# Vision tower block on eight cores: two kinds of copies in attention made by ScalarE instead of VectorE

## The chip, the cores and the metric

The program runs on the 8 cores of one Trainium2 chip, the same instructions on each. No core sends anything to another. The metric is the time of one execution in microseconds of device time, that of the slowest core. The kernel before takes 795.72 us (median of 2 runs, 795.45 and 796.0).

## The reference

The kernel computes a tower for 32 images of 1025 tokens with 64 features. Its last layer is the one that the change touches: causal attention with 4 query heads and 2 key/value heads of 16 features, then a mixture of 8 experts. Shortened:

```
q = (h @ wq.T).reshape(B, T, 4, 16).transpose(0, 2, 1, 3)     # k, v: 2 heads, repeated to 4
q, k = rotate(q), rotate(k)
scores = jnp.einsum('bhtd,bhsd->bhts', q, k) / jnp.sqrt(16.)
scores = jnp.where(causal, scores, -1e30)
att = jax.nn.softmax(scores, axis=-1)
y = jnp.einsum('bhts,bhsd->bhtd', att, v)
x = x + y @ wo.T
```

## The kernel before

Each core holds its own 4 images (BO) on 128 partitions. `front_phase` does the layers ahead, some 350 us; `back_phase` does this last layer: normalization, projections, attention, experts. In it the engines run blocks of code of their own, in the order in which it is written, and are tied by semaphores that count.

Attention of an image runs through transposed scores, in three query groups (NTC = 3, of TC = 342 queries each). A group q meets 3, 6 or 9 blocks of 128 keys, so an image has NPC = 18 pieces. For each piece, TensorE makes two steps "s" (`score`, lines 1546 and 1549: scores of two heads and the causal mask into one of the two PSUM slots `ps`), ScalarE takes each through the exponential (line 1639, `prob`), and TensorE adds the values weighed with them, step "w" (`weigh`, line 1563), into `av`. The values have a column of ones, so `av` holds the sums of the exponentials too.

When the last piece of a group is weighed (p in `ends`: 2, 8, 17), the group is finished. VectorE copies `av` from PSUM to `yv` (line 1717, at the step "w" that ended it), which lets TensorE make the denominators by a matrix product out of `yv`, step "d" (line 1572, back into `av`). ScalarE takes their logarithm (line 1628, `lden`) and its negative exponential (line 1632, `rec`); VectorE multiplies, step "r" (line 1722); GpSimd finishes `yn`; TensorE projects it, step "o" (line 1205) into a slot `ps`, and VectorE adds it to the residual (line 1218). "d" stands two pieces after the group's last one in the order, "r" three and "o" five.

The maxima which the exponentials are taken against are found ahead. TensorE computes plain scores of a unit of the next image, step "m" (`top_unit`, lines 1497 and 1500) into one of the two half slots `mp`, and VectorE reduces each to row maxima (`reduce`, line 1658, 47 units an image). After a group's last unit VectorE joins them (step "j", lines 1666 to 1679) to `nm`. Then TensorE turns `nm` (step "t", `turn`, line 1507, three transposes into a slot `ps`), VectorE copies the turned 8 x 342 values to `nmT` (`copy_turned`, line 1688), and SP sends them by two DMAs into two rows of `q_stack` (line 1282), where the next scores of that group read them. The first two groups of the first image are turned ahead of the loop, in `before()`, through `av` in place of `ps`.

`steps` writes the list ORDER of such steps for an image, and all engines walk the same list, each doing what is its own. Slots of `ps` are handed out in the order of "s", "t" and "o": `slot_free(n)` on TensorE waits until what used slot n - 2 is done, for an "s" its exponential, for a "t" the count `nm_copied`, for an "o" the residual's addition. `mp` has the same rule with `reduced`. In the last image no maxima are left to find, and the order is filled with the router's steps (TAIL_WORK: square6, var6, logits, choose, `we`), which VectorE does in 26 small operations.

Under ScalarE's block, ahead of the images, stands a wait for all stores of the projections' parts (`stored`), since `prob` lies where they were. Then the expert stage runs, limited by TensorE, in a fixed order (lines 1779, 1798).

Of the kernel before, what the change touches and what calls it, by code (L numbers as in the profile page):

```python
# [912 lines left out]
def back_phase(nc, P, A, H3, XO, HN, cst, E, parts_d, out_d, out_stored):  # L913
# [6 lines left out]
    with ExitStack() as c:  # L920
# [109 lines left out]
        def steps(i):  # L1030
# [19 lines left out]
            for p in range(NPC):  # L1050
                for z, step in enumerate((("s", 2 * p), ("s", 2 * p + 1), ("w", p - 1))):
                    out += [step] + tops.get(3 * p + z, [])
                for q in range(NTC):
                    if p == ends[q - 1] + 2 if q else p == 1:
                        out.append(("d", q - 1))
                    if p == ends[q - 1] + 3 if q else p == 2:
                        out.append(("r", q - 1))
                    if p == ends[q - 1] + 5 if q else p == 4:
                        out.append(("o", q - 1))
                out += TAIL_WORK.get(p, []) if last else []  # L1060
            if last:
                out += [("w", NPC - 1), ("d", NTC - 1), ("we", 1), ("r", NTC - 1)]
# [10 lines left out]
        def absent(i, kind, what):  # L1073

            return i == 0 and kind in "wdro" and what < 0
# [169 lines left out]
        with nc.Block() as block:  # L1245
# [368 lines left out]
            def _(act):  # L1614
# [3 lines left out]

                def image(i):
                    n = BASE[i]  # L1620
                    for kind, u in ORDER[i]:
                        if absent(i, kind, u):
                            continue
                        if kind == "d":
# [26 lines left out]
            def _(dve):  # L1651
# [32 lines left out]
                def copy_turned(slot, x, q):  # L1684
                    dve.wait_ge(nm_turned, NTC * x + q + 1)
                    if x:
                        dve.wait_ge(tops_in[q], TOPS_IN * x)
                    nc.vector.tensor_copy(nmT[q][:], slot[0:2 * NH, 0:TC]).then_inc(nm_copied, 1)

                def before():  # L1690
                    for q in range(2):
# [3 lines left out]
                        copy_turned(av[q], 0, q)  # L1695

                def image(i):
                    n = BASE[i]
                    for kind, what in ORDER[i]:
# [8 lines left out]
                        elif kind == "t":  # L1708
                            copy_turned(slot[:, 0, :], *what)
                        elif kind == "w" and what % NPC in ends:  # L1710
                            q = pieces[what][0] if what >= 0 else -1
                            x = (NTC * i + q) % 2

                            dve.wait_ge(summed, NPC * i + what + 1)
                            if NTC * i + q >= 2:
                                dve.wait_ge(y_normed, NTC * i + q - 1)
                            nc.vector.tensor_copy(yv[x], av[x][:, 0:TC]).then_inc(y_copied, 1)
# [370 lines left out]
```

## Time and profile before

The profiled execution took 800.35 us; its slowest core (core 4) has a span of 798.5 us from the first to the last instruction. The stage of the change lies from 441 to 634 us of it.

| | kernel before |
|---|---|
| median of the runs | 795.72 us |
| profiled execution, its slowest core's span | 800.35 us, 798.5 us |
| spans of the eight cores | 786.3 to 798.5 us |
| TensorE busy (of the span) | 695.2 us (87%) |
| VectorE busy | 550.0 us (69%) |
| ScalarE busy | 396.8 us (50%) |
| GpSimd busy | 150.5 us (19%) |
| reductions of line 1658 | 188, 108.3 us busy, 606 ns each |
| exponentials of line 1639 | 144, 82.0 us busy, 595 ns each |

How to read it: PE is TensorE's matrix product and PEld its weight load, DVE is VectorE, ACT ScalarE, POOL GpSimd, SP the queue that issues DMAs. The arrow in "prob<-pair" reads "written from". "pair" is the name of all four double banks of PSUM, whatever they serve as (`ps`, `mp`, `av`). What stands in brackets or behind "<-" after an idle time is what ended it. PE's ends are modelled, and successive products overlap by some tens of ns up to 0.2 us in the rows.

### The profile page before, as it was taken

To read this page: it belongs to the slowest core of one execution; us is meant where nothing else is said; L and a number is where in the kernel's file an instruction comes from. 1 tells how busy PE (TensorE), PEld (TensorE's weight loads), DVE (VectorE), ACT (ScalarE), POOL (GpSimd) and SP (SyncE) were. 2 spreads that over 40 slices of the span, in tenths; PEclk is the share of its full clock that TensorE was granted. 3 is DMA by queue.
4 is the path that set the end of the run, shared out by engine and by line. 5 is a ranking of instruction groups with operands and counts; after the bars stand their busy time and mean duration, and the time that the engine had idled before them with its cause. 6 is when DMAs were issued, how large, how long until landed. Compare 5 with 4: busy or idle time off the path is not lost. (4 is left out here: it accounts for less than half of the span.)

```text
span 798.5 us, 20199 instructions; the slowest of 8 cores (786.3 to 798.5 us)
## 1 busy us (share of the span) xinstructions
PE 695.2 (87%) x8414; PEld 400.3 (50%) x8414; DVE 550.0 (69%) x1043; ACT 396.8 (50%) x671; POOL 150.5 (19%) x128
## 2 busy tenths in 40 slices
PE   5988887989999996995765899899999779899998
PEld 4754442647775652443544445444444345455554
DVE  1466765875577953653668688777863769988887
ACT  2444334237887886675531344454537544333332
POOL 0000553840001330004066011211204300000000
PEclk9998998999999997998885799998989899999999
DMA  7530000000005530004167040300000000000000
GB/s 198 135 111 1 2 2 1 2 1 3 3 9 164 170 95 1 2 2 116 78 106 131 2 62 1 61 2 1 2 1 1 2 1 3 15 3 16 2 16 15
DMA packets 18682, 30.69 MB, mean 38 GB/s; under 512 B 6078, under 2 KB 7872, under 8 KB 18464
## 3 DMA queue, kind: packets, MB, share of 16 engines
q1 hardware_dynamic: 18016, 28.35, 14.6%
q8 instruction: 67, 1.10, 0.6%
q10 hardware_dynamic: 576, 1.05, 0.4%
q14 instruction: 23, 0.19, 0.1%
HBM read 25.78 MB, written 3.55 MB: 37 GB/s over the span
## 5 line engine op out<-in xcount | busy, mean ns | idle before, releaser
L1658 DVE TENSOR_REDUCE mx<-pair 114x1 f32<-114x456 f32 (+3 forms) x188 | 108.3, 606 | 29.3 <-PE pair L1500 16.7
L1639 ACT ACTIVATE prob<-pair 128x684 f32<-128x684 f32 (+5 forms) x144 | 82.0, 595 | 83.4 <-PE pair L1549 61.0
L675 ACT ACTIVATE gelu_out<-front_ps,b 128x514 f32<-128x514 f32 x128 | 82.0, 687 | 43.3 <-issue 25.5
L1779 PE MATMUL pair<-HN,ex_w 64*64 64x257 f32 x1408 | 99.6, 396 | 1.8 <-DVE ex_hu L1896 1.3
L1865 ACT ACTIVATE sq<-pair 128x514 f32<-128x514 f32 x88 | 52.8, 600 | 96.0 <-PE pair L1779 95.9
L250 POOL TENSOR_TENSOR sq<-HC 128x514 f32<-128x514 f32 x42 | 47.5, 1152 | 216.7 <-ACT HC L350 164.6
L1497 PE MATMUL pair<-k_stack,q_stack 96*114 96x456 bf16 (+3 forms) x240 | 77.2, 360 | 12.6 <-DVE mx L1658 6.9
L537 PE MATMUL front_ps<-XN,w 64*64 64x257 f32 x1024 | 73.4, 389 | 0.7 <-DVE XN L338 0.7
L1896 DVE TENSOR_TENSOR ex_hu<-sq,pair 128x514 f32<-128x514 f32 x88 | 60.6, 688 | 15.0 <-PE pair L1779 9.8
L1779 PEld LDWEIGHTS pair<-HN,ex_w 64*64 64x64 f32 x1408 | 47.8, 135 | 44.2 <-DVE ex_hu L1896 30.3
L1546 PE MATMUL pair<-q_stack,k_stack 98*128 98x342 bf16 (+8 forms) x288 | 61.2, 284 | 5.3 <-ACT prob L1639 3.1
L1908 DVE TENSOR_TENSOR ex_hu<-ex_hu,pair 128x514 f32<-128x514 f32 x88 | 60.8, 691 | 6.4 <-PE pair L1779 3.6
L553 PE MATMUL front_ps<-gelu_out,w2c 64*64 64x257 f32 x896 | 61.4, 383 | 0.1
L1798 PE MATMUL pair<-ex_hu,ex_w 64*64 64x257 f32 x704 | 55.5, 385 | 5.6 <-DVE ex_out L1885 5.4
L1497 PEld LDWEIGHTS pair<-k_stack,q_stack 96*114 96x114 bf16 x240 | 33.1, 143 | 50.5 <-DVE mx L1658 37.1
L338 DVE TENSOR_TENSOR XN<-HC,front_ps 128x514 f32<-128x514 f32 x64 | 42.0, 686 | 19.3 <-PE front_ps L97 10.0
L537 PEld LDWEIGHTS front_ps<-XN,w 64*64 64x64 f32 x1024 | 41.6, 134 | 15.4 <-ACT gelu_out L675 3.5
L1563 PE MATMUL pair<-prob,v 128*32 128x342 f32 (+8 forms) x576 | 48.0, 406 | 0.0
L244 ACT ACTIVATE sq<-HC 128x514 f32<-128x514 f32 x54 | 31.3, 625 | 24.3 <-PE front_ps L268 23.6
L553 PEld LDWEIGHTS front_ps<-gelu_out,w2c 64*64 64x64 f32 x896 | 33.5, 132 | 15.6 <-ACT XN L687 6.1
L1757 POOL TENSOR_TENSOR lden<-two,lden 128x342 f32<-128x342 f32 x12 | 10.9, 911 | 160.2 <-DVE lden L1722 160.2
L1546 PEld LDWEIGHTS pair<-q_stack,k_stack 98*128 98x128 bf16 (+1 forms) x288 | 27.2, 104 | 25.2 <-ACT prob L1639 9.7
(229 smaller groups left out, 1254.0 us busy)
## 6 DMA issues: line engine op xcount, KB each, us to landing
gelu_out<-in_patches SPq DMA_DIRECT2D x16, 393.5 KB
silu_sel_hid<-sel_rows SPq DMA_DIRECT2D x32, 128.5 KB, 3.3
sel<-sel_rows SPq DMA_DIRECT2D x32, 128.5 KB, 3.4
q_stack<-parts_d SPq DMA_DIRECT2D x24, 128.5 KB, 4.4
parts_d<-part SPq DMA_DIRECT2D x12, 192.8 KB, 6.6
k_stack<-parts_d SPq DMA_DIRECT2D x24, 64.2 KB, 4.7
ex_w<-in_ex_w SPq DMA_DIRECT2D x2, 704.0 KB, 7.8
out<-ex_out ACTq DMA_DIRECT2D x4, 257.0 KB, 2.4
```

Source lines behind the costliest of these rows:

```text
L537: last = nc.tensor.matmul(S[n % 2][rows(z), h, 0:CH], w1[rows(h), 128 * m + 64 * z:128 * m + 64 * z + 64], XN[rows(h), i, q, :], start=Tru ...
L553: last = nc.tensor.matmul(S[2][rows(h), q, 0:CH], (w2 if own(x) else w2c)[rows(z), m, :], gelu_out[rows(z), x % 2, m, q, h, :], start=turn ...
L675: nc.scalar.activation(gelu_out[:, i % 2, m, q, :, :], S[(4 * i + k) % 2][:, :, 0:CH], ACT.Gelu_apprx_tanh, bias=b1[:, m:m + 1]).then_inc( ...
L1497: last = nc.tensor.matmul(to, Q[g][0:HD * NT, h, TB * t:TB * t + TB], K[g][0:HD * NT, h // 2, s:s + w], start=True, stop=not edge)
L1546: last = nc.tensor.matmul(slot[0:m, z, 0:w], K[i % 3][:, kv, SB * s:SB * s + m], Q[i % 3][:, 2 * kv + z, t0:t0 + w], start=True, stop=not ...
L1639: nc.scalar.activation(prob[(u // 2) % 3][0:m, 2 * kv:2 * kv + 2, 0:w], ps[n % 2][0:m, :, 0:w], ACT.Exp, scale=0.25).then_inc(expd, 1)
L1658: nc.vector.tensor_reduce(out, places[(NU * x + n) % len(places)][0:TB, 0:nh * w].rearrange("p (h n) -> p h n", h=nh), axis=AX.X, op=ALU.m ...
L1779: last = nc.tensor.matmul(out[64 * c:64 * c + 64, h, 0:CH], w[64 * h:64 * h + k, 128 * t + 64 * c:128 * t + 64 * c + 64], x[64 * h:64 * h ...
L1798: last = nc.tensor.matmul(yp[64 * h:64 * h + 64, q, 0:CH], w2[64 * z:64 * z + 64, t, :], hu[2 * (tile % 3) + q][64 * z:64 * z + 64, h, :], ...
L1865: nc.scalar.activation(sl[n % 2][:], gp[:, :, 0:CH], ACT.Silu).then_inc(silu_done, 1)
L1896: nc.vector.tensor_tensor(buf[:], sl[n % 2][:], up[:, :, 0:CH], ALU.mult).then_inc(gated, 1)
L1908: nc.vector.tensor_tensor(buf[:], buf[:], wp[:, :, 0:CH], ALU.mult).then_inc(weighted, 1)
```

## The change

Both kinds of copies leave VectorE's program and enter ScalarE's, as an activation with the function Copy. In the list ORDER a new step "y" stands for the copy of `av` to `yv`: after the first score step of the piece two after the group's last one. The copy of the turned maxima stays at the step "t". The first two copies of turned maxima come at the start of ScalarE's block, behind its wait for the stores.

```diff
@@ steps(i)
                 for z, step in enumerate((("s", 2 * p), ("s", 2 * p + 1), ("w", p - 1))):
                     out += [step] + tops.get(3 * p + z, [])
+                    if z == 0:
+                        out += [("y", q - 1) for q in range(NTC) if p == (ends[q - 1] + 2 if q else 1)]
...
             if last:
-                out += [("w", NPC - 1), ("d", NTC - 1), ("we", 1), ("r", NTC - 1)]
+                out += [("w", NPC - 1), ("y", NTC - 1), ("d", NTC - 1), ("we", 1), ("r", NTC - 1)]
...
-            return i == 0 and kind in "wdro" and what < 0
+            return i == 0 and kind in "wdroy" and what < 0
@@ block of ScalarE
+                def copy_turned(slot, x, q):
+
+                    act.wait_ge(nm_turned, NTC * x + q + 1)
+                    if x:
+                        act.wait_ge(tops_in[q], TOPS_IN * x)
+                    nc.scalar.activation(nmT[q][:], slot[0:2 * NH, 0:TC], ACT.Copy).then_inc(nm_copied, 1)
+
+                for q in range(2):
+                    copy_turned(av[q], 0, q)
+
                 def image(i):
...
+                        if kind == "t":
+                            copy_turned(ps[n % 2][:, 0, :], *u)
+                        if kind == "y":
+                            x = (NTC * i + u) % 2
+
+                            act.wait_ge(summed, NPC * i + (ends[u] if u >= 0 else -1) + 1)
+                            if NTC * i + u >= 2:
+                                act.wait_ge(y_normed, NTC * i + u - 1)
+                            nc.scalar.activation(yv[x], av[x][:, 0:TC], ACT.Copy).then_inc(y_copied, 1)
                         if kind == "d":
@@ block of VectorE
-                def copy_turned(slot, x, q):
-                    dve.wait_ge(nm_turned, NTC * x + q + 1)
-                    if x:
-                        dve.wait_ge(tops_in[q], TOPS_IN * x)
-                    nc.vector.tensor_copy(nmT[q][:], slot[0:2 * NH, 0:TC]).then_inc(nm_copied, 1)
...
-                        copy_turned(av[q], 0, q)
...
-                        elif kind == "t":
-                            copy_turned(slot[:, 0, :], *what)
-                        elif kind == "w" and what % NPC in ends:
-                            q = pieces[what][0] if what >= 0 else -1
-                            x = (NTC * i + q) % 2
-
-                            dve.wait_ge(summed, NPC * i + what + 1)
-                            if NTC * i + q >= 2:
-                                dve.wait_ge(y_normed, NTC * i + q - 1)
-                            nc.vector.tensor_copy(yv[x], av[x][:, 0:TC]).then_inc(y_copied, 1)
```

There are 12 copies of each kind. TensorE's order of work is the same in both kernels. Lines after the change have moved by 2 to 21: line 1658 is 1679 in the changed kernel, 1639 is 1660, 1628 is 1649.

VectorE in the second half of the first image, before: L1688 is the copy of turned maxima, L1717 that of the value sums, L1658 a reduction.

```order
L1218 TENSOR_TENSOR XO<-XO,pair 64x342
L1658 TENSOR_REDUCE mx<-pair 114x1
L1674 TENSOR_SCALAR nmh<-mx 114x12
L1678 CAST nm<-nmh 114x3x4
L1679 SCALAR_TENSOR_TENSOR nm<-mx,nmh 114x3x4
L1658 TENSOR_REDUCE mx<-pair 114x1 x3
L1688 CAST nmT<-pair 8x342
L1658 TENSOR_REDUCE mx<-pair 114x1
L1717 COPY yv<-pair 128x342
L1658 TENSOR_REDUCE mx<-pair 114x1 x4
```

The same place of VectorE in the changed kernel:

```order
L1220 TENSOR_TENSOR XO<-XO,pair 64x342
L1679 TENSOR_REDUCE mx<-pair 114x1
L1695 TENSOR_SCALAR nmh<-mx 114x12
L1699 CAST nm<-nmh 114x3x4
L1700 SCALAR_TENSOR_TENSOR nm<-mx,nmh 114x3x4
L1679 TENSOR_REDUCE mx<-pair 114x1 x8
```

The eight reductions that stood around two copies now follow one another.

ScalarE from the end of the first image into the second, before: L1639 are exponentials, L1628 and L1632 the two operations on denominators.

```order
L1639 ACTIVATE prob<-pair 1x2x2 x2
L1639 ACTIVATE prob<-pair 128x684 x2
L1639 ACTIVATE prob<-pair 128x2x214 x2
L1628 ACTIVATE lden<-pair 128x342
L1632 ACTIVATE rec<-lden 128x342
L1639 ACTIVATE prob<-pair 128x2x86 x2
L1639 ACTIVATE prob<-pair 128x684 x4
L1628 ACTIVATE lden<-pair 128x342
```

The same place of ScalarE in the changed kernel (L1660 the exponentials, L1644 the copy to `yv`):

```order
L1660 ACTIVATE prob<-pair 1x2x2 x2
L1660 ACTIVATE prob<-pair 128x684 x2
L1660 ACTIVATE prob<-pair 128x2x214
L1644 ACTIVATE yv<-pair 128x342
L1660 ACTIVATE prob<-pair 128x2x214
L1649 ACTIVATE lden<-pair 128x342
L1653 ACTIVATE rec<-lden 128x342
L1660 ACTIVATE prob<-pair 128x2x86 x2
L1660 ACTIVATE prob<-pair 128x684 x3
L1644 ACTIVATE yv<-pair 128x342
L1660 ACTIVATE prob<-pair 128x684
L1649 ACTIVATE lden<-pair 128x342
```

The copy stands between the two exponentials of one piece, one exponential ahead of the logarithm for which it is the first step. No load of an activation table stands among the rows.

The end of ScalarE's part in attention, before (L1860 is the table of the expert stage):

```order
L1639 ACTIVATE prob<-pair 1x2x2 x2
L1628 ACTIVATE lden<-pair 128x342
L1632 ACTIVATE rec<-lden 128x342
L1853 UNCONDITIONAL_BRANCH
L1860 ACT_TABLE_LOAD
```

And in the changed kernel:

```order
L1660 ACTIVATE prob<-pair 1x2x2 x2
L1644 ACTIVATE yv<-pair 128x342
L1649 ACTIVATE lden<-pair 128x342
L1653 ACTIVATE rec<-lden 128x342
L1857 UNCONDITIONAL_BRANCH
L1864 ACT_TABLE_LOAD
```

The last copy stands directly before the last logarithm, with no operation of VectorE between.

## Rows read from the trace of the kernel before

**Rows 1.** Busy us (instructions) of PE, PEld, DVE, ACT, POOL; clock, DMA; core 4.
```profile
441.00:591.00 150.00, 136.72 (x1156) 69.27 (x1156) 118.81 (x244) 69.02 (x124) 21.58 (x24) 0.94 0.12 18
591.00:634.00 43.00, 37.45 (x343) 18.05 (x340) 21.47 (x47) 26.14 (x50) 11.98 (x11) 0.90 0.00 1
```

**Rows 2.** Waits from 441 to 634: us in total, times, longest us.
```profile
PE pair L1497 <- DVE mx L1658: 6.9, 18, 1.3
...
DVE yv L1717 <- PE pair L1563: 4.7, 3, 2.2
```

**Rows 3.** Groups by line, 441 to 591: count, busy us, mean ns, idle before.
```profile
L1688 DVE CAST nmT<-pair 8x342 bf16<-8x342 f32 x10 | 5.0, 500 | 3.5 <-PE pair L1507 3.5
...
L1717 DVE COPY yv<-pair 128x342 f32<-128x342 f32 x8 | 4.0, 502 | 0.0
...
L1628 ACT ACTIVATE lden<-pair 128x342 f32<-128x342 f32 x8 | 3.6, 456 | 17.4 <-PE pair L1572 17.4
```

**Rows 4.** TensorE in order of time, its waits behind copies: start, length, [idle before].
```profile
454.81 0.40 PE L1497 MATMUL pair<-k_stack,q_stack 96*114 96x456 bf16 x1 [0.21 <-DVE mx L1658]
...
473.84 0.40 PE L1497 MATMUL pair<-k_stack,q_stack 96*114 96x456 bf16 x1 [0.27 <-DVE mx L1658]
...
494.69 0.22 PE L1549 MATMUL pair<-mask,ident 128*128 128x128 bf16 x1
494.74 0.26 PE L1546 MATMUL pair<-q_stack,k_stack 98*128 98x214 bf16 x1
494.84 0.22 PE L1549 MATMUL pair<-mask,ident 128*128 128x128 bf16 x1
495.31 0.40 PE L1497 MATMUL pair<-k_stack,q_stack 96*114 96x456 bf16 x1 [0.26 <-DVE mx L1658]
...
503.84 0.31 PE L1497 MATMUL pair<-k_stack,q_stack 96*114 96x228 bf16 x1 [0.61 <-DVE mx L1658]
...
530.09 0.32 PE L1546 MATMUL pair<-q_stack,k_stack 98*128 98x342 bf16 x1 [0.18 <-DVE XO L1218]
...
548.42 0.31 PE L1497 MATMUL pair<-k_stack,q_stack 96*114 96x228 bf16 x1 [1.26 <-DVE mx L1658]
...
569.02 0.40 PE L1497 MATMUL pair<-k_stack,q_stack 96*114 96x456 bf16 x1 [0.25 <-DVE mx L1658]
...
570.43 0.40 PE L1497 MATMUL pair<-k_stack,q_stack 96*114 96x456 bf16 x1 [0.30 <-DVE mx L1658]
```

**Rows 5.** VectorE in order of time around one of the copies.
```profile
494.22 0.50 DVE L1717 COPY yv<-pair 128x342 f32<-128x342 f32 x1
...
496.80 0.63 DVE L1658 TENSOR_REDUCE mx<-pair 114x1 f32<-114x456 f32 x1 [0.41 <-PE pair L1497]
```

**Rows 6.** ScalarE in order of time, last image.
```profile
613.48 2.67 ACT L1639 ACTIVATE prob<-pair 128x684 f32<-128x684 f32 x4 [1.05 <-PE pair L1546]
616.90 0.46 ACT L1628 ACTIVATE lden<-pair 128x342 f32<-128x342 f32 x1 [0.74 <-PE pair L1572]
```

**Rows 7.** All engines in order of time, end of attention.
```profile
630.91 0.24 PE L1563 MATMUL pair<-prob,v 1*32 1x2 f32 x8
...
631.63 0.50 DVE L1717 COPY yv<-pair 128x342 f32<-128x342 f32 x1
...
632.19 1.51 PE L1572 MATMUL pair<-yv,attn_sel 128*128 128x342 f32 x2 [1.04 <-DVE yv L1717]
```

**Rows 8.** Line 1263, the stores of the parts, issued 398.3 to 430.1.
```profile
DMA to landing us min/median/max: 3.2/6.6/8.8
```

**Rows 9.** Line 1282, DMAs of turned maxima: issue ns min/median/max, first and last start.
```profile
L1282 SPq DMA_DIRECT2D q_stack<-nmT x24: 572/573/701, 430.5 to 592.7; - x24
```

**Rows 10.** Before the first image: VectorE's join, then the first score.
```profile
436.59 2.71 DVE L1674 TENSOR_SCALAR nmh<-mx 114x12 bf16<-114x12 f32 x1
...
440.50 0.50 DVE L1688 CAST nmT<-pair 8x342 bf16<-8x342 f32 x1 [0.93 <-PE pair L1507]
...
441.11 0.44 PE L1546 MATMUL pair<-q_stack,k_stack 98*128 98x342 bf16 x1 [0.74 <-issue]
```

## The prediction

> **What bounds the kernel now.** I read first the busy time by stretch [rows 1]. From 441 to 591 us TensorE is busy 136.7 of 150 us, VectorE 118.8, ScalarE 69.0. From 591 to 634 us, the last image, TensorE has 37.5 of 43 us, ScalarE 26.1, VectorE 21.5. So TensorE leads in both, with 13.3 and 5.5 us idle. VectorE's time can matter only where TensorE waits for it, and the most that any relief of another engine can bring here is TensorE's idle time, 18.8 us.
>
> The waits say how much of it is VectorE's: 18 times, 6.9 us in all, TensorE's unit of plain scores finds its half slot `mp` still unreduced [rows 2]. The two engines are coupled with a depth of two: TensorE may be at most two units ahead of the reductions, so half a microsecond of other work in VectorE's queue reaches TensorE where it arrives at the next unit before the queue has recovered. I then went through TensorE's and VectorE's rows in order of time behind each of the 24 copies. The pattern is that of [rows 4, 5] near 494: the copy begins at 494.22, VectorE then works without a gap until it waits itself at 496.80 for 0.41 us, and in between TensorE stands still once, before 495.31. Behind that gap of VectorE nothing of the copy is left.
>
> **What is removed.** The groups by line give 0.50 us for each copy of either kind [rows 3], so VectorE loses 24 x 0.50 = 12.0 us. It loses waits too: before the copies of turned maxima it stood 3.5 us in all for the transposes [rows 3]. Neither sum is the gain. The gain at a place is the smaller of 0.50 us and what TensorE stood still between the copy and VectorE's next gap. The idle printed there is too small, since successive products overlap in the rows: a masking product of 0.22 us is followed by the next after 0.05 us (494.69 to 494.74), so the unit at 495.31 could have begun at 494.89. It lost 0.42 us where 0.26 is printed [rows 4]. I add 0.16 us to each printed idle.
>
> By place, with the starts of TensorE's waits from [rows 4]:
> - copy at 453.7: 0.21 + 0.16 at 454.81, and as much at a second unit a microsecond later, capped at 0.50
> - copies at 471.8 and 472.8: 0.27 + 0.16 = 0.43
> - 494.2: 0.42
> - 500.9: 0.61 at 503.84, capped at 0.50
> - 527.7 (turned maxima): 0.18 + 0.16 = 0.34 at 530.09, for the residual's addition that stands behind the same reductions
> - 539.9: the pattern of 494 once more, 0.25 + 0.16 = 0.41
> - 548.3 and 549.8: nothing. The large wait of 1.26 us ended at 548.42, for a reduction that stood ahead of the copy
> - 567.9: 0.25 at 569.02 and 0.30 at 570.43, capped at 0.50
>
> The other copies of this stretch are followed by no wait of TensorE. The sum is 0.50 + 0.43 + 0.42 + 0.50 + 0.34 + 0.41 + 0.50 = 3.1 us. These add up, as after each place TensorE and VectorE are both earlier by the same amount.
>
> The last copy is on the chain that ends the stage [rows 7]. The last values are weighed by 630.91 + 0.24 = 631.15, but VectorE, busy with the routing weights, copies only from 631.63, and the denominators' product begins at 632.19. On ScalarE nothing stands ahead of it: 631.15 + 0.46 and some 0.05 for the semaphore give 631.7, 0.5 us earlier. The expert stage starts that much earlier, since TensorE's and ScalarE's chains into it both come out of this product.
>
> Two turned copies are waited for directly (before the first image, where the copy from 440.50 ends at 441.00 and the first score begins at 441.11 [rows 10], and at the start of the last image). There only the difference of the durations is gained, 0.50 - 0.46, together 0.1 us. The very first copy, at 427.8, gives nothing: behind it an operation of the join on 12 values a partition takes 2.71 us from 436.59 [rows 10], beside GpSimd's work on the experts' weights, which ends at the same time. Earlier reductions only make that stay longer. The three other copies of the last image begin only when TensorE has weighed the last values, after 4.7 us of VectorE's own waiting in all, the longest 2.2 [rows 2], and no wait of TensorE follows from them.
>
> **What is added.** ScalarE gets 24 operations. Its copy to `yv` is not in the trace; the nearest is the logarithm that reads the same 128 x 342 values of `av`, 0.456 us [rows 3]. VectorE's 0.50 us for the same values bounds it from the other side; I take 0.46, as the nearer row is of the same engine, bank and size. A shorter copy would gain only at the end of the stage, where it is waited for. No table load comes with it (the order's rows have none). 24 x 0.46 = 11.0 us, on an engine that is idle 81 of 150 and 17 of 43 us [rows 1].
>
> What stands behind a copy to `yv` on ScalarE is the second exponential of the piece, and behind that the logarithm. The logarithm waited 17.4 us for its product in 8 times, 2.2 us each [rows 3], so its place is safe. The exponential frees the slot for a score that comes about 1.5 us later. The tightest place is the last image's at 613.5: four exponentials follow without a gap to 616.15, and then 0.74 us are idle [rows 6]. The copy comes after the third, at 615.5, and is done at 615.96, when TensorE wants it at 616.02. The fourth ends at 616.6, and 0.28 of the 0.74 us of slack remain. So I cost the added work at nothing. If that cover were gone, each of the 22 copies in the loop would cost 0.46 us, 10 us in all, which is the bound from above. A turned copy comes directly behind the transposes or behind one exponential, at worst 0.5 us later than VectorE's. Its slot is wanted 1.5 us and more after that, and its DMAs, two of SP's each, serve scores at least 2 us away.
>
> One wait is new. The first two turned copies stand behind ScalarE's wait for the stores. These were issued up to 430.1 and take 6.6 us in the median, 8.8 at most, to land [rows 8], so that they are there at 436.7 (438.9 at worst). The copy takes 0.5, the first of its two DMAs is issued in 0.6 us [rows 9], and the second should land within 3.2 us of its own issue, the shortest landing of the stores [rows 8], which are far larger: 436.7 + 0.5 + 0.6 + 3.2 = 441.0. The first score began at 441.11 [rows 10]. I take nothing, by bounds of 0 and 2 us.
>
> **Sum.** 3.1 + 0.5 + 0.1 = 3.7 us less, with bounds from 0 to 6. By the profiled execution's own time that is 800.35 - 3.7 = 796.6 us. This execution is 4.6 us above the median of the runs, 795.72, and from this median I forecast **792.0 us**.
>
> **Rivals.**
> - *Nothing changes (794.7 to 796.7).* TensorE is the busiest engine in both stretches [rows 1], and what it doesn't lose to VectorE it would lose to ScalarE or to its next wait. For it speaks that 13 of the 24 copies are followed by no wait of TensorE at all. Against it, the rows at seven places where only reductions behind the copy hold it. The Trainium skill's page "Perfetto Trace Analysis" (section "Identifying the Most-Contended Engine") says to improve the engine with the highest occupancy; relief of VectorE alone would by that rule leave 795.7.
> - *VectorE's relief counts in full (784 to 788).* All 12 us of copies and part of the 3.5 us of waits pass on, up to 795.7 - 12 = 783.7. For it: the stretch alternates between the two engines. Against: TensorE's printed waits for reductions are 6.9 us in all [rows 2], and most of that does not follow a copy.
> - *ScalarE becomes late (797 to 801, slower).* The copy between the two exponentials of a piece delays the second, and the score for its slot, then the weighing, wait. It decides where ScalarE's idle time before the logarithm is under 0.46 us; the least that I found is 0.74 [rows 6]. In the last image ScalarE already holds TensorE up in some places, and with all 22 copies at 0.46 us less the 3.7 gained the time would be 795.7 + 10 - 3.7 = 802. With the new wait for stores at its worst, 2 us more.
> - *Table loads around each copy* would cost tens of microseconds; the order's rows exclude them.
>
> **How the numbers follow.** Forecast (789.5 to 794.5): 0.60. Nothing: 0.20. Full relief: 0.07. ScalarE late: 0.12. Something large: 0.01. The range that leaves out no more than 2 in 10 goes from 788 to 796.5. A change of 2% (16 us, about what a measurement of this kernel can tell from none) would need more than the 12 us of work that is moved: faster 0.02, same 0.96, slower 0.02.
>
> **What would show it.** In the profile after, VectorE's busy time is 12 us less and ScalarE's 11 more. TensorE's waits for reductions fall from 6.9 us to about 4, its waits for exponentials stay as they are. The copies last 0.46 us each on ScalarE, and the last product of denominators begins 0.5 us after the last values are weighed. The stretch from the first score to the first product of the experts, 193 us on core 4, shortens by 3.7 us. The forecast is wrong if TensorE waits longer for exponentials, or if the first score waits for the first turned maxima.

## The result, and the profile after

The changed kernel takes 793.8 us (median of 31 runs), the kernel before 797.34 us (30 runs beside them). The ratio is 0.9956, with a 95% interval of 0.9936 to 0.9976: 3.5 us less, between 1.9 and 5.1. That is the same within 2%. The medians here and below count every execution, also those that are some per cent longer at a lower TensorE clock on one die, and the ratios and intervals leave these out. Forecast were 3.7 us less than 795.72, and the time lies in the range. The sum is right though some of its terms are not, and two effects that it left out cancel in part, so the closeness of the total is partly luck.

The profiled execution took 794.75 us, and its slowest core is core 0 (span 792.9 us). The page's busy time:

```profile
PE 687.3 (87%) x8414; PEld 397.5 (50%) x8414; DVE 534.9 (67%) x1019; ACT 404.8 (51%) x695; POOL 153.8 (19%) x128
```

Different cores are the slowest in the two profiles, and cores differ by several microseconds, mostly with TensorE's clock. So what follows is read from two cores at the same granted clock, before core 5 and after core 1, over the stretch from the first score to the experts' first product. Columns as in [rows 1]. First before core 5:

```profile
435.40:625.70 190.30, 171.07 (x1498) 86.33 (x1498) 140.09 (x290) 95.44 (x174) 33.23 (x35) 0.96 0.09 14
```

And after, core 1:

```profile
435.50:622.90 187.40, 170.18 (x1496) 86.58 (x1496) 131.50 (x268) 103.03 (x196) 33.55 (x35) 0.96 0.10 14
```

The stretch is 2.9 us shorter. 22 operations have left VectorE and entered ScalarE. VectorE's busy time falls by 8.6 us and ScalarE's rises by 7.6. That is less than 22 rows of 0.50 and 0.46, and the reason is in the rows in order of time. VectorE around a copy, before core 5:

```profile
488.23 0.50 DVE L1717 COPY yv<-pair 128x342 f32<-128x342 f32 x1
488.64 1.75 DVE L1658 TENSOR_REDUCE mx<-pair 114x1 f32<-114x456 f32 x3
```

ScalarE around the same copy, after, core 1:

```profile
488.19 0.45 ACT L1644 ACTIVATE yv<-pair 128x342 f32<-128x342 f32 x1
488.53 0.54 ACT L1660 ACTIVATE prob<-pair 128x428 f32<-128x428 f32 x1
```

Successive rows overlap. A copy of 0.50 us puts off VectorE's next operation by 0.42 us (488.23 to 488.64 here, and 0.42 to 0.43 for 19 of the 24 on this core), and a copy of 0.45 puts off ScalarE's by 0.34. 22 x 0.42 = 9.2 and 22 x 0.34 = 7.5 us are near the two differences of busy time.

The groups of the copies on ScalarE, by line, of the after kernel's core 0 from 430 to 628 us (columns as in [rows 3]):

```profile
L1649 ACT ACTIVATE lden<-pair 128x342 f32<-128x342 f32 x12 | 5.5, 456 | 16.0 <-PE pair L1574 16.0
L1644 ACT ACTIVATE yv<-pair 128x342 f32<-128x342 f32 x12 | 5.4, 452 | 2.9 <-PE pair L1565 2.9
...
L1626 ACT ACTIVATE nmT<-pair 8x342 bf16<-8x342 f32 x12 | 5.1, 436 | 14.2 <-DMA parts_d<-part 8.7 <-PE pair L1509 5.4
```

The value sums take 452 ns, the turned maxima 436, where VectorE took 502 and 500 [rows 3]. The first turned copy alone waited 8.7 us for the stores. The Trainium skill, page "ScalarE: Activation LUTs", section "What ACT_TABLE_LOAD costs", gives 186 ns + 0.833 ns an element for an activation with immediate scale and bias, an estimate of 471 ns here, and an overlap of some 93 ns between neighbours. This trace has 452 ns, and an overlap of some 110 (0.45 against 0.34).

The waits in this stretch on cores of like clock, first before core 5:

```profile
DVE mx L1658 <- PE pair L1500: 10.9, 21, 1.3
DVE mx L1658 <- PE pair L1497: 10.7, 24, 2.2
...
PE pair L1497 <- DVE mx L1658: 6.9, 18, 1.3
...
PE pair L1546 <- ACT prob L1639: 3.1, 5, 1.1
```

And after, core 1:

```profile
DVE mx L1679 <- PE pair L1502: 14.4, 25, 2.7
DVE mx L1679 <- PE pair L1499: 13.8, 27, 3.6
...
PE pair L1499 <- DVE mx L1679: 5.8, 13, 1.3
PE pair L1548 <- ACT prob L1660: 3.1, 5, 1.1
```

Five of TensorE's waits for reductions are gone, with 1.1 us printed, or 1.1 + 5 x 0.16 = 1.9 us with the overlap that the prediction added. VectorE's own waits for scores grew from 21.6 to 28.2 us: most of the freed time became idle time of VectorE. Exponentials are waited for exactly as before. So ScalarE's new work is hidden.

The end of attention, all engines, after, core 0, answers to [rows 7]:

```profile
625.62 0.24 PE L1565 MATMUL pair<-prob,v 1*32 1x2 f32 x8
...
625.92 0.46 ACT L1644 ACTIVATE yv<-pair 128x342 f32<-128x342 f32 x1 [2.92 <-PE pair L1565]
...
626.43 1.51 PE L1574 MATMUL pair<-yv,attn_sel 128*128 128x342 f32 x2 [0.58 <-ACT yv L1644]
```

From the start of the last weighing to that of the denominators' product it is 0.81 us, where it was 1.28.

The first score answers to [rows 10]. After, core 5, all engines:

```profile
425.79 1.47 SPq L1265 DMA_DIRECT2D parts_d<-part  x3
...
432.54 0.73 PE L1509 MATMUL pair<-ident,nm 114*8 114x114 f32 x3 [5.34 <-DVE nm L1700]
435.67 0.78 ACT L1626 ACTIVATE nmT<-pair 8x342 bf16<-8x342 f32 x2 [10.94 <-DMA parts_d<-part]
436.14 2.57 SPq L1284 DMA_DIRECT2D q_stack<-nmT  x4
...
438.64 0.44 PE L1548 MATMUL pair<-q_stack,k_stack 98*128 98x342 bf16 x1 [5.36 <-DMA q_stack<-nmT]
```

Both sets of maxima were turned by 433.3, but ScalarE took both copies only from 435.67, when the last stores had landed (435.51), and TensorE stood still for 5.4 us. This is so on three cores, with 3.2, 4.9 and 5.4 us (cores 0, 4, 5). On the other five TensorE stood still 0.6 us, on all eight of before's profile 0.7. Other kernels with these copies on VectorE do show late first scores (below, e6).

### The profile page after: what moved, and what is told of

It reads as the page before. It is cut to its first block and busy times, and to the rows that moved or that the text cites. A ratio compares the mean times of both kernels' runs of the same rounds, so it can differ in the third digit from the quotient of the medians.

```text
span 792.9 us, 20199 instructions; the slowest of 8 cores (783.0 to 792.9 us)
## 1 busy us (share of the span) xinstructions
PE 687.3 (87%) x8414; PEld 397.5 (50%) x8414; DVE 534.9 (67%) x1019; ACT 404.8 (51%) x695; POOL 153.8 (19%) x128
## 5 line engine op out<-in xcount | busy, mean ns | idle before, releaser
L1660 ACT ACTIVATE prob<-pair 128x684 f32<-128x684 f32 (+5 forms) x144 | 82.6, 596 | 61.9 <-PE pair L1551 40.8
L250 POOL TENSOR_TENSOR sq<-HC 128x514 f32<-128x514 f32 x42 | 51.1, 1238 | 211.8 <-ACT HC L350 161.6
```

The source lines that it names most:

```text
L1660: nc.scalar.activation(prob[(u // 2) % 3][0:m, 2 * kv:2 * kv + 2, 0:w], ps[n % 2][0:m, :, 0:w], ACT.Exp, scale=0.25).then_inc(expd, 1)
```

## What was to be told apart

The theory on the result: (a) the value sums give the gain, at places that can be listed; (b) the turned copies give nothing; (c) the wait for stores that stands ahead of the first copies costs the first score 2 to 5 us on some cores; (d) ScalarE is nowhere late. The rivals: the gain comes from the turned copies as well, ScalarE's load takes something back, or the difference is of TensorE's clock alone.

TensorE's 1497 products of the stretch have the same order in all kernels. So the k-th product of two kernels can be compared, both counted from the first score, and each change of their difference has a place. For before core 5 against after core 1 (times of place as in the prediction):

| place | predicted gain | measured |
|---|---|---|
| 453.7 | 0.50 | 0.29 |
| 471.8, 472.8 | 0.43 | 0.57 |
| 494.2 | 0.42 | 0.42 |
| 500.9 | 0.50 | 0 |
| 527.7 | 0.34 | 0 |
| 539.9 | 0.41 | 0.42 |
| 548.3, 549.8 | 0 | 0.26 |
| 567.9 | 0.50 | 0.30 |
| start of the last image | 0.1 | 0.5, in other pairs from 0.2 |
| end | 0.5 | 0.47 |

Up to the last image the steps come back within 0.02 us when before core 5 is set against after's cores 3, 6 and 7. In the last image TensorE's clock falls to its lower level at slightly different products, so that the step at its start goes from 0.2 to 0.6 us over these pairs, and the last products lie up to 0.3 us to either side. Between before core 2 and after core 2 nothing of the end's step is lost before the experts.

Lengths of the stretch in the table below are means over eight cores of the profiled execution. "Low clock" is the part of it in which TensorE's granted clock was at its lower level. "First score" is TensorE's idle time ahead of it. A time is the median where a kernel was timed, else of one run. The kernel before had a median of 797.72 beside the first four of the experiments and 797.04 beside the last three, and a single run of 806.15 beside e5 to e8. The three groups ran on three chips, so times of different groups aren't to be set side by side.

| kernel | us | ratio, 95% | stretch | low clock | first score |
|---|---|---|---|---|---|
| before | 797.34 | | 191.56 | 20.9 | 0.74 |
| after | 793.8 | 0.9956 (0.9936 to 0.9976) | 187.22 | 16.6 | 2.05 |
| e1, after again | 795.84 | 0.9946 (0.9911 to 0.9981) | 187.28 | 16.6 | 1.7 |
| e2, wait behind | 794.19 | 0.9938 (0.9906 to 0.9969) | 187.06 | 16.4 | 1.0 |
| e3, sums only | 792.69 | 0.9947 (0.9910 to 0.9984) | 188.41 | 19.0 | 0.7 |
| e4, turned only | 799.23 | 1.0015 (0.9984 to 1.0046) | 191.60 | 21.8 | 1.4 |
| e5, ScalarE's copy twice | 798.21 | | 188.60 | 18.4 | 0.7 |
| e6, VectorE's copy twice | 808.33 | | 195.33 | 23.4 | 1.5 |
| e7, last sum only | 807.13 | | 191.81 | 22.4 | 1.2 |
| e8, copy a step later | 799.04 | | 188.85 | 17.3 | 0.8 |
| e9, own queue | 793.41 | 0.9964 (0.9935 to 0.9993) | 188.87 | 20.8 | 1.0 |
| e10, wait behind again | 794.98 | 0.9974 (0.9947 to 1.0002) | 187.33 | 16.7 | 0.7 |
| e11, two places | 801.44 | | 192.80 | 25.1 | 1.2 |

## The wait for stores: e1, e2, e10, e9

**e1** is the changed kernel once more, unedited, to be compared on one chip.

> The changed kernel once more, beside the next one. Where the idle time before the first score product is read on all eight cores: if ScalarE's wait for the stores makes the first turned maxima late, some cores show 2 to 5 us there in place of 0.6, and the others nothing. Stretch from the first score to the first product of the experts: 187 us in the mean over the cores, where the kernel before had 191.6. Time 3 to 4 us under the kernel before.

The ratio is 0.9946, and the first score was late on three of eight cores again, but on others than before: 1, 2 and 7, by 3.4, 4.5 and 2.9 us. It is not a matter of the core.

**e2** puts ScalarE's wait behind the first two copies.

```diff
-                act.wait_ge(p3_done, BO)
-                for k in range(2):
-                    act.wait_ge(stored[k], PARTS_OUT * (BO // 2))
-
                 def copy_turned(slot, x, q):
...
                 for q in range(2):
                     copy_turned(av[q], 0, q)
 
+                act.wait_ge(p3_done, BO)
+                for k in range(2):
+                    act.wait_ge(stored[k], PARTS_OUT * (BO // 2))
+
                 def image(i):
```

> The changed kernel with ScalarE's wait for the stores put behind the first two copies of turned maxima. If that wait is what delays the first score, its idle time is 0.6 us on all eight cores, the stretch behind it stays at 187 us, and the time falls by 1 to 2 us against the changed kernel (slowest core). If instead the DMAs of the turned maxima are late by their own (SP's queue, the DMA engines busy with stores), some cores still show 2 to 5 us, and the time stays.

The waits of 3 to 5 us are gone, but three cores still show 1.5 to 1.9 us. One of them, core 3, TensorE in order of time:

```profile
439.37 0.44 PE L1548 MATMUL pair<-q_stack,k_stack 98*128 98x342 bf16 x1 [1.88 <-DMA q_stack<-nmT]
```

The first group's two DMAs were issued there from 431.5, right behind the last store (431.2). The last store landed at 439.1, and the score began 0.3 us later. On core 1 the issue was at 437.0, the landing at 444.4, the score at 444.7. So there is a second cause: the DMAs of the maxima are behind the stores themselves, however early they are issued. Expected were 0.6 us everywhere or 2 to 5 on some cores, and what came lies between. **e10** is the same kernel again.

> The kernel of e2 once more, beside e9 and the changed kernel in one comparison: idle before the first score 0.6 us on most cores and at most 2.8 us (until the stores have landed), never the 3 to 5 us of the changed kernel. Ratio to the kernel before 0.994.

Only one core waits, 1.1 us. With the wait ahead of the copies (after, e1, e4) TensorE stood idle ahead of the first score for 2.2 us or more on 9 of 24 cores. With it behind (e2, e5, e8, e10) 7 of 32 had 1.0 to 1.9 us and none more.

The second cause is in the kernel before too, though its own profile does not show it. In e6, e7 and e11 the first two copies are VectorE's as before, and 11 of 24 cores wait 1.0 to 4.3 us. e6, core 2, TensorE:

```profile
441.75 0.44 PE L1546 MATMUL pair<-q_stack,k_stack 98*128 98x342 bf16 x1 [4.27 <-DMA q_stack<-nmT]
```

Its last store landed at 441.3. The two causes can be told apart by the time from the last store's landing to the first score. It is 3.1 to 3.2 us on all nine late cores with the wait ahead: the copy and two DMAs come only then. On the late cores without it, with the DMAs on SP's queue, it is 0.5 us or less. So of the idle time of after's core 5 about 2.8 us come from the new wait (landing at 435.5, a score at 435.8 in place of 438.64), and the rest from the stores. The same estimate on after's cores 0 and 4 gives 2.6 and 2.9, in the mean over eight cores 1.0 of the 1.3 us more.

So theory (c) holds for the place, and its 2 to 5 us are in part the second cause's. In the time it does not show: the intervals of after, e1, e2 and e10 overlap, and the means of the first score differ by about 1 us. e2 and e10, the same kernel, have 0.9938 and 0.9974, 2.9 us apart (0.994 was expected again), so a microsecond can't be read from them.

**e9** tries the second cause: the first group's two DMAs go through ScalarE's own queue, with the edit of e2.

```diff
-                for q in range(NTC):
+                for q in range(1, NTC):
                     tops(0, q)
...
                     copy_turned(av[q], 0, q)
+                    if q == 0:
+                        act.wait_ge(nm_copied, 1)
+                        for a in range(2):
+                            act.dma_start(Q[0][HD * NT + a:HD * NT + a + 1, :, 0:TC],
+                                          nmT[0][NH * a:NH * a + NH, :]).then_inc(tops_in[0], 16)
```

> The kernel of e2 with the two DMAs of the first turned maxima issued by ScalarE on its own queue, right behind the copy, in place of SP's queue, where they stand behind the last three stores of 193 KB each. In e2 three cores still stood 1.5 to 1.9 us before the first score, until 0.3 us after the last store had landed. If the order within SP's queue is the cause, the DMAs land some 2 us after the copy, and the idle time is 0.6 us on all cores. If the DMA engines' load is the cause, it stays at 1.5 to 2 us on some cores. In the time at most 1 us on the slowest core, inside the interval.

The answer is mixed: six cores stand 0.6 us, two 1.9 and 2.7 (cores 2 and 3). On core 1 the score began at 437.0 and did not wait for the stores, the last of which landed at 437.3. On core 3 it waited:

```profile
438.89 0.44 PE L1548 MATMUL pair<-q_stack,k_stack 98*128 98x342 bf16 x1 [2.66 <-DMA q_stack<-nmT]
```

One reading is a rule of the Trainium skill, page "DMA: Bandwidth & Descriptors", section "Queues, rings and completion order": a DMA's count lands only after every earlier write of the DMA engines that carry it, also those of other queues. Core 3 agrees with it: 2.7 us waited through a queue of its own. That its score and core 1's came before the very last store had landed (439.5 and 437.3) would need the small DMAs to lie on engines that had finished, which no row here shows. What decides between the cores stays open.

## Which copies give the gain: e3, e4, e7, e11

**e3** moves the value sums alone, the turned maxima stay on VectorE.

```diff
                 def image(i):
...
-                        if kind == "t":
-                            copy_turned(ps[n % 2][:, 0, :], *u)
                         if kind == "y":
@@ block of VectorE
+                        copy_turned(av[q], 0, q)
...
+                        elif kind == "t":
+                            copy_turned(slot[:, 0, :], *what)
```

> Only the 12 copies of value sums moved to ScalarE, those of turned maxima left on VectorE. If only TensorE's waits behind a copy count, nearly all the gain is here: 2.0 us in the loop, 0.45 at its end, the stretch 188 us, the time 2.5 to 3 us under the kernel before, and no core waits for the first turned maxima. If each copy that leaves VectorE counted alike, half of the gain would be here, 1.5 us.

**e4** moves the turned maxima alone.

```diff
-                        if kind == "y":
...
-                            nc.scalar.activation(yv[x], av[x][:, 0:TC], ACT.Copy).then_inc(y_copied, 1)
@@ block of VectorE
+                        elif kind == "w" and what % NPC in ends:
...
+                            nc.vector.tensor_copy(yv[x], av[x][:, 0:TC]).then_inc(y_copied, 1)
```

> Only the 12 copies of turned maxima moved to ScalarE, with the wait for the stores ahead of the first two, the copies of value sums left on VectorE. By TensorE's waits behind a copy: 0.3 to 0.6 us gained in the stretch, and on some cores 2 to 5 us lost before the first score, so the slowest core is between 1 us faster and 2 us slower. If each copy counted alike: 1.5 us gained in the stretch.

TensorE's waits for reductions, core 2 of each, e3 first:

```profile
PE pair L1499 <- DVE mx L1667: 5.7, 13, 1.3
```

```profile
PE pair L1499 <- DVE mx L1672: 7.1, 19, 1.3
```

With the sums moved the waits fall as in the changed kernel, with the turned copies moved they stay as before. At a like clock e3's stretch is 2.6 us shorter, by the same steps as the changed kernel's but for one: at 471.8 and 472.8 it gains 0.42 in place of 0.57. The missing 0.15 us is the one step that e4 shows up to the last image, and at a like clock e4's whole stretch is 0 to 0.5 us shorter. So the value sums carry nearly all of it, by place and by length of the stretch. In the time e3 can't be told from the changed kernel (0.9947 and 0.9946 beside each other). The turned copies alone bring no gain in the time, and bring the new wait with them.

**e7** moves only the very last value sum, **e11** only two copies at places where I had predicted gains of 0.50 and 0.34 that did not come: the value sum at 500.9 and the turned maxima at 527.7.

```diff
@@ e7, block of ScalarE
+                            if NTC * i + u == NTC * BO - 1:
+                                act.wait_ge(summed, NPC * BO)
...
+                                nc.scalar.activation(yv[x], av[x][:, 0:TC], ACT.Copy).then_inc(y_copied, 1)
@@ e11, block of ScalarE
+                        if kind == "t" and u == (2, 1):
...
+                        if kind == "y" and i == 1 and u == 0:
```

> The kernel before with only the very last copy of value sums on ScalarE. The last product of denominators begins 0.45 to 0.5 us earlier behind the last weighed values, and nothing else in the stretch moves. A rival: VectorE's routing work or the next product holds the end, and the stretch stays.

> The kernel before with only two copies on ScalarE: the value sums of the second image's first group (at 500.9 us of the trace of before) and the turned maxima for the third image's second group (at 527.7). The prediction put 0.50 and 0.34 us on them. The comparison of before and after, product by product, shows no step at either place. If the missing steps are real (VectorE has nothing to reduce there without the copy), the stretch stays within 0.1 us up to the third image; if they were lost by other changes around them, 0.84 us are gained.

e7, the end of attention on its core 0, all engines:

```profile
620.92 0.24 PE L1563 MATMUL pair<-prob,v 1*32 1x2 f32 x8
...
621.23 0.46 ACT L1630 ACTIVATE yv<-pair 128x342 f32<-128x342 f32 x1 [2.92 <-PE pair L1563]
...
621.74 1.40 PE L1572 MATMUL pair<-yv,attn_sel 128*128 128x342 f32 x2 [0.58 <-ACT yv L1630]
```

It is 0.82 us from the weighing to the product, so the end's 0.46 us come with this one copy alone. In the mean length of the stretch they can't be seen, for e7 spent 22.4 us at the lower clock. Cores of like clock show them: between before's core 2 and e7's core 4 (0.96 granted on both) the products run within 0.03 us of each other up to the last weighing, then 0.42 us apart, and the stretches are 189.12 and 188.70 us.

e11 shows no step at either of its places: up to the third image its products run within 0.1 us of before's. Its waits (core of the page) are those of before:

```profile
PE pair L1499 <- DVE mx L1670: 6.9, 18, 1.3
```

So the missing gains at 500.9 and 527.7 are no side effect of other moves. Why there is none at 500.9: the join that follows the copy ends with an operation of GpSimd. Before, core 5 (its 495 to 497 us answer to 501 to 503 in [rows 4]), VectorE's operation on 12 values and GpSimd's beside it:

```profile
495.85 0.92 POOL L1760 TENSOR_TENSOR yn<-rec,lden 128x342 f32<-128x342 f32 x1
...
496.27 0.53 DVE L1674 TENSOR_SCALAR nmh<-mx 114x12 bf16<-114x12 f32 x1
```

The same place after, core 1, all engines:

```profile
494.05 0.63 DVE L1679 TENSOR_REDUCE mx<-pair 114x4 f32<-114x456 f32 x1 [0.18 <-PE pair L1502]
...
494.72 0.93 POOL L1764 TENSOR_TENSOR yn<-rec,lden 128x342 f32<-128x342 f32 x1
...
495.00 0.68 DVE L1695 TENSOR_SCALAR nmh<-mx 114x12 bf16<-114x12 f32 x1
...
496.73 0.31 PE L1499 MATMUL pair<-k_stack,q_stack 96*114 96x228 bf16 x1 [0.70 <-DVE mx L1679]
```

Without the copy VectorE is early and loses part of that waiting for TensorE's score (0.18 us). The rest goes in the join: its operation starts earlier beside GpSimd's and lasts 0.68 us in place of 0.53, and in both kernels it ends 0.03 us behind GpSimd's (496.80 and 496.77, 495.68 and 495.65). What comes behind it is no earlier, and TensorE waits 0.70 us where it had waited 0.62. In e11 the operation lasts 0.68 us too, and in e6, where a second copy puts it off until GpSimd's is nearly done, 0.17. So what the copy cost VectorE here was hidden behind GpSimd.

At 527.7 it is a wait for TensorE. After, core 1, where the copy had stood:

```profile
521.71 0.63 DVE L1679 TENSOR_REDUCE mx<-pair 114x1 f32<-114x456 f32 x1 [0.41 <-PE pair L1499]
```

The residual's addition behind this reduction comes no earlier, and TensorE waits 0.18 us for it in both kernels.

## What the work costs where it lies: e5, e6, e8

**e5** makes ScalarE's copy twice (into `lden`, overwritten later), with the edit of e2. **e6** does so on VectorE in the kernel before. **e8** places the copy one step later in the order, with the edit of e2.

```diff
@@ e5, ScalarE, changed kernel
+                            nc.scalar.activation(lden[x], av[x][:, 0:TC], ACT.Copy)
                             nc.scalar.activation(yv[x], av[x][:, 0:TC], ACT.Copy).then_inc(y_copied, 1)
@@ e6, VectorE, kernel before
+                            nc.vector.tensor_copy(lden[x], av[x][:, 0:TC])
                             nc.vector.tensor_copy(yv[x], av[x][:, 0:TC]).then_inc(y_copied, 1)
@@ e8, steps(i)
-                    if z == 0:
+                    if z == 1:
                         out += [("y", q - 1) for q in range(NTC) if p == (ends[q - 1] + 2 if q else 1)]
```

> The kernel of e2 with each copy of value sums on ScalarE done twice (first to a spare place), 12 x 0.45 us more on ScalarE. If its idle time covers the copies, the stretch grows by the last copy alone, 0.45 us, and by 0.1 to 0.3 us at the tightest place of the last image. If ScalarE's load counts, the stretch grows by 2 to 5.4 us.

> The kernel before with each copy of value sums on VectorE done twice, 12 x 0.50 us more on VectorE. If a copy costs what TensorE stands still behind it, the stretch grows by about as much as moving these copies away shortened it, 2.5 to 4 us, of which 0.5 at the end. If VectorE's work counted in full it would grow by 6 us, if it were hidden by 0.5.

> The kernel of e2 with the copy of value sums one step later in the order, behind the second exponential of its piece. The copy then ends 0.5 to 0.7 us later, and the product of denominators must wait for it wherever it was ready before: the stretch grows by 2 to 5 us (11 places). If the place were free, nothing would change.

e5, TensorE's waits, core of the page:

```profile
PE pair L1548 <- ACT prob L1661: 3.1, 5, 1.1
...
PE pair L1574 <- ACT yv L1645: 1.1, 2, 0.9
```

With twelve copies more TensorE's waits for exponentials are still the 3.1 us in 5 of the kernel before. The stretch is 1.5 us longer than e2's, part of it with 2.0 us more at the lower clock, and 0.5 us in waits for the copy itself (1.1 against 0.6). Product by product, two places in the loop lose 0.26 and 0.25 us against e2, behind the copies of 518.9 and 614.0, both at the denominators' product; only the second was expected. So nine of the eleven copies in the loop can be twice as long unseen, and two of them not wholly.

e6, the same view:

```profile
PE pair L1497 <- DVE mx L1658: 9.3, 21, 1.3
```

Twelve copies more on VectorE cost 3.8 us in the mean, 2.8 to 3.6 on cores of like clock, in steps of 0.41 to 0.42 us at six places and one of 0.43 at the end. A step is never 0.50: it is what the copy puts off the next operation, 0.42. And 12 x 0.42 = 5.0 us would be the whole: VectorE's sums reach TensorE at a bit more than half of their number. The move of these copies gave back about as much as their doubling cost.

e8, core of the page:

```profile
PE pair L1574 <- ACT yv L1644: 1.3, 3, 0.6
```

The copy one step later costs TensorE's denominators 0.7 us more of waiting (0.6 in the changed kernel, at the end alone), and the stretch 1.8 us over e2's, some of it again with the clock. Expected were 2 to 5 us at 11 places. There are three, with 0.20, 0.55 and 0.5 us, behind the copies of 472.8, 518.9 and 614.0; the other eight show no step.

## Why the prediction was right, and where not

- **The bound.** Right. TensorE leads, and what could be won was part of its idle time behind single copies. The largest rival on the fast side (12 us in full) fell: 9 us of VectorE's busy time gave 2.9. "Nothing changes" fell too. The Trainium skill's "Perfetto Trace Analysis", section "Identifying the Most-Contended Engine", says to optimize the most-contended engine first, and the prediction's rival took from it that relief of another would leave the time where it was. The trace does not agree with that reading: TensorE's stretch at 90% busy got 2.9 us shorter with VectorE's relief. In the loop the coupling through two half slots is why.
- **Gains by place.** 3.1 us predicted in the loop, 2.3 measured. The step that failed is the gain's size: "the smaller of 0.50 us and what TensorE stood still". The first member should have been 0.42, the time by which a copy puts off the next row, so that three places capped at 0.50 were too large from the start. A third member was missing: what VectorE can use before it is held again. At 527.7 (0.34 predicted) a wait for TensorE's next score takes all of it, at 500.9 (0.50) such a wait takes part and a join that ends with GpSimd's operation the rest. The places at 453.7 and 567.9 gave 0.29 and 0.30 instead of 0.50, and why not 0.42 stays open. At 549.8 I had 0 and it gave 0.26. Where both members were read well (494.2, 539.9) the numbers met, 0.42 and 0.42.
- **TensorE's waits for reductions** were to fall to about 4 us and fell to 5.8, as two places did not come and only the printed part vanishes.
- **The end.** Right: 0.5 predicted, 0.46 to 0.47 measured, and alone in e7.
- **Turned copies.** Of the loop's sum only the 0.34 at 527.7 was put on them alone, and it was wrong; e4 shows 0.15 up to the last image, at 471.8. Where TensorE waits for such a copy directly, the difference of durations (0.50 - 0.46) was too small a term. Ahead of the first score TensorE stands 0.58 us in place of 0.74 on cores with nothing else late, 0.16 less: after the transposes VectorE began 0.13 us later (440.37 to 440.50), ScalarE 0.04 (434.91 to 434.95 on after's core 1).
- **ScalarE.** Right: 452 ns where 460 were taken, waits for exponentials unchanged even when the copy is doubled. The rival "ScalarE becomes late" fell.
- **Busy time.** 12 us less on VectorE and 11 more on ScalarE were forecast. In the stretch, with 22 of the 24 copies, it is 8.6 and 7.6, since rows of 0.50 and 0.46 overlap with their neighbours. The step that failed is the same as in the loop: a row's length was taken for what it costs its engine.
- **The new wait for the stores** was costed at nothing, by bounds of 0 and 2 us. This step failed. TensorE's idle time is unchanged on five cores and 3.2 to 5.4 us on three, 1.3 us more in the mean (2.05 - 0.74), of which the wait itself makes about 1.0. The sizes in the term were not too small: the score came 3.1 us behind the landing where the sum allowed 4.3, and the stores landed 6.4 to 8.6 us after the last issue on these cores. What was wrong is the time there was. I read only core 4, where from the last store's issue to the end of the second turn there are 10.3 us. On core 7 before, and on cores 0, 4 and 5 after, they are 6.3. "The first score waits for the first turned maxima" was named as what would make the forecast wrong, and it happened on three cores.
- **Clock.** Not in the sum. In the mean over eight cores the stretch fell by 4.3 us (191.56 to 187.22), at like clock by 2.7 to 2.9. The rest, some 1.5 us, goes with 4.3 us less at TensorE's lower clock. In all kernels with the value sums on ScalarE (after, e1, e2, e3, e5, e8, e9, e10) the time at the lower clock is 16.4 to 20.8 us in the mean. In those with them on VectorE (before, e4, e6, e7, e11) it is 20.9 to 25.1. The means nearly touch, through single cores at 33 us, but by core it is plain: 20 us or more on 29 of 40 cores with the sums on VectorE and on 4 of 64 with them on ScalarE. So it goes with the sums' place, but by what way no run here shows.

The mean of the spans fell by 2.8 us (791.1 to 788.3): 4.3 less in the stretch, 1.3 more ahead of it, and 0.2 more elsewhere. So the right total holds one overestimate (0.8 in the loop) and two omissions of opposite sign, and that it came within 0.2 us of the measured difference is luck.

## What to carry to other kernels

Where two engines are coupled by a short ring of slots, moving work off the second one gains at a place the least of three: what the operation puts off its follower (from start to start, not its row's length), what the first engine stood still behind it, and what the second has left until it is held itself, by the first engine or, as at 500.9, by a third. Put a copy on an engine whose program begins with a wait for DMAs only after that wait has been looked at on every core, not on the slowest one. And a gain of microseconds must be read by place, from cores at the same granted clock, as the clock moves the length by more than the gain.

## What was not expected of the hardware

- TensorE's clock moved the same stretch of the same kernel by 5 us between two cores. Before, core 0 has 0.92 granted where core 5 has 0.96, and 195.5 against 190.3 us:

```profile
434.00:629.50 195.50, 176.69 (x1496) 88.73 (x1496) 140.46 (x290) 95.44 (x174) 33.21 (x35) 0.92 0.09 14
```

- A small DMA behind large ones lands with them. The first group's turned maxima (two DMAs of four rows of 342 values) were issued right behind the last stores in e2, and on the three cores that waited their score could begin only 6.7 to 7.1 us after the second of them was issued (432.3 to 439.4 on core 3). On after's core 5, where the stores had landed, the score began 1.8 us after the second issue (436.9 to 438.6).
- The time from the last stores' issue to the end of the second turn has two values, 10.3 and 6.3 us, on cores that run the same program. GpSimd works then on the experts' weights in two operations of 3.9 us. Where it is 10.3, the join's operation on 12 values [rows 10] ends together with the second of them, where it is 6.3 with the first: on after's core 5 at 432.2, while the second ended at 436.1. This holds on all 104 cores of the 13 profiles, 54 with 10.3 and 50 with 6.3. Every late first score is on one of the 50, none on the 54. Which core goes which way was not tried.
- The same operation of the join takes 0.17 us when GpSimd is idle (483 times in the 13 profiles). 765 times it began while GpSimd was at work. In all of these but one it ended 0.03 us behind GpSimd's operation, or after its own 0.17 us where that was later, to within 0.04 us. The longest took 3.1 us.
